# Attention constants built at the end of the scan stage, its last sequence in halves, and the first loads of two stages ahead of their barriers

**Profiler page.** The page is one execution under the profiler, slowest core; times in us unless marked ns, Lnnn a source line. Parts: engine busy times, 40 slices in busy tenths (PEclk is TensorE's granted clock), DMA queues, the critical chain, the costliest instruction groups (busy, mean ns, idle before and its releaser), DMA issues. The chain is left out here.

```text
span 852.6 us, 12224 instructions
## 1 busy us (share of the span) xinstructions
PE 630.7 (74%) x2800; PEld 377.8 (44%) x2800; DVE 690.8 (81%) x1380; ACT 427.8 (50%) x907; POOL 632.7 (74%) x445
## 2 busy tenths in 40 slices
PE   2578696796796895895895766728989985299880
PEld 1233242442432532442443323316877774199780
DVE  4598999999999999999999999505888887157774
ACT  1657447457456465465465543215454541067761
POOL 3769789699699699799799799341566666228887
PEclk9879889899998899898898999959999995589995
DMA  6334534444344344244344341031222331576640
GB/s 175 144 112 166 150 115 136 148 124 151 136 136 160 113 160 151 98 160 151 102 156 151 119 159 55 13 56 44 76 75 70 91 118 37 172 241 219 223 152 23
DMA packets 60005, 107.44 MB, mean 126 GB/s; under 512 B 12760, under 2 KB 34470, under 8 KB 59954
## 3 DMA queue, kind: packets, MB, share of 16 engines
q1 hardware_dynamic: 56594, 99.96, 36.6%
q0 software_dynamic: 2784, 6.37, 2.1%
q10 hardware_dynamic: 576, 0.53, 0.2%
HBM read 82.86 MB, written 11.57 MB: 111 GB/s over the span
## 5 line engine op out<-in xcount | busy, mean ns | idle before, releaser
L348 POOL TENSOR_TENSOR hc<-hb,cR 128x1024 f32<-128x1024 f32 x128 | 299.8, 2353 | 60.1 <-DVE hb L620 57.1
L735 PE MATMUL pY<-hc,ident 128*128 128x512 f32 x512 | 257.5, 641 | 52.1 <-POOL hc L348 49.8
L456 ACT ACTIVATE pA<-delta,aneg 128x512 f32 (+1 forms) x256 | 173.9, 691 | 165.9 <-DVE hb L620 153.4
L735 PEld LDWEIGHTS pY<-hc,ident 128*128 128x128 f32 x512 | 99.8, 203 | 201.4 <-issue 114.1
L620 DVE TENSOR_TENSOR_SCAN hb<-pA,bt 128x512 f32<-128x512 f32 x144 | 167.3, 1203 | 0.3
L620 DVE TENSOR_TENSOR_SCAN hb<-pA,btp 128x512 f32<-128x512 f32 x112 | 135.6, 1211 | 10.3 <-ACT pA L456 8.9
L341 POOL TENSOR_TENSOR btp<-dtu,bR 128x1024 f32<-128x1024 f32 x56 | 131.9, 2356 | 5.7 <-ACT dtu L422 5.7
L608 DVE TENSOR_TENSOR bt<-pU,bR 128x1024 f32<-128x1024 f32 x72 | 86.3, 1199 | 1.2 <-ACT dtu L422 1.2
L694 PE MATMUL pre<-xnT,wtap 128*128 (+1 forms) x128 | 64.2, 651 | 3.2 <-DVE delta L574 2.1
L1160 ACT ACTIVATE a_pr<-a_pS,a_nmx 128x128 f32<-128x128 f32 x128 | 34.7, 382 | 33.6 <-DVE a_nmx L1253 33.6
L1711 ACT ACTIVATE m_hT<-m_pH,m_w1s 128x128 f32<-128x128 f32 x156 | 42.6, 381 | 13.4 <-PE m_pH L1750 13.4
(11 more groups left out here) (199 smaller groups left out, 1071.1 us busy)
## 6 DMA issues: line engine op xcount, KB each, us to landing
bR<-bc_rows SPq DMA_DIRECT2D x64, 512.0 KB, 4.7
cR<-bc_rows SPq DMA_DIRECT2D x64, 512.0 KB, 3.9
m_w1s<-w1x SPq DMA_DIRECT2D x39, 322.0 KB, 3.2
m_rows<-ysort SPq DMA_DIRECT2D x39, 130.0 KB, 2.5
x_grouped<-x SPq DMA_DIRECT2D x64, 32.0 KB, 1.9
a_xg<-x_grouped SPq DMA_DIRECT2D x16, 128.0 KB, 2.1
w1x<-in_L_ffn_W SPq DMA_DIRECT2D x8, 256.0 KB, 3.5
w<-in_L_ffn_W SPq DMA_DIRECT2D x8, 256.0 KB, 3.9
```

The source lines that it names most:

```text
L348: nc.gpsimd.tensor_tensor(hc[:, n % HCB], hb[:, n % 4], cR[:, n // 2 % RQ, n % 2].unsqueeze(1).to_broadcast([P, H, L]), ALU.mult).then_inc ...
L456: nc.scalar.activation(pA[:, h], at(delta, i, off=h * L), ACT.Exp, scale=aneg[:, h, n:n + 1]).then_inc(s_a, 1)
L735: mm = nc.tensor.matmul(pY[:, h], ident[:], hc[:, n % HCB, h], start=(n == 0), stop=False)
```

**Starting point.**

| | before |
|---|---|
| median of 3 runs | 854.33 us |
| the profiled execution's own time | 854.37 us |
| its span, first to last instruction | 852.6 us |
| TensorE matmul busy | 630.7 us (74%) |
| VectorE busy | 690.8 us (81%) |
| ScalarE busy | 427.8 us (50%) |
| GpSimd busy | 632.7 us (74%) |
| mean granted TensorE clock | 0.886 |

**Computes.**

```python
def reference(x, ...):                    # x: 8 sequences x 512 tokens x 128
    x = layernorm(x + mamba(x))           # mamba itself adds x once more
    return layernorm(x + ffn(x))

def mamba(x):
    x_ssm, z = split(layernorm(x) @ W_in)            # 256 channels each
    u = silu(causal_conv(x_ssm, 4 taps))
    dt_low, B, C = split(u @ W_x)
    delta = softplus(dt_low @ W_dt + b_dt)
    for t in tokens:                                 # 16 states for each channel
        h = exp(delta * A) * h + delta * B * u
        y = sum(h * C, states)
    return x + ((y + u * D) * silu(z)) @ W_out

def ffn(x):
    y = layernorm(x + attention(x)) * g1 + be1       # 4 heads of 32, over the 8 sequences of one token position
    return layernorm(y + experts(y)) * g2 + be2      # 8 experts, the best one per token, relu, 512 wide
```

**Patch.** The mask, the routing constants, the transposed weights and the folded bias are made at the end of the scan stage, in its block, and the small block after it is gone. The mask is made by two VectorE operations from an iota instead of fifteen selects on GpSimd. The skip term is summed at state 0 instead of state 15, in every sequence. In the last sequence the last state product is made in halves by GpSimd and VectorE, the gate runs in halves, each token tile has its own place in PSUM and its own signal for the statistics, the normalisation is done by VectorE from mean and rstd (ScalarE did it from a shift), and the stores are issued by two queues. SyncE issues the attention's first two loads of x ahead of the barrier, and the experts' first weights and rows ahead of the next one. In the attention's last step the ranks of the step before are taken ahead of the logits. Two buffers share memory with others (the conv taps with `yg`, `x1` with part of `xall`).

```diff
@@ scan stage, SyncE and ScalarE: stores, first loads of x
-                for g in range(GT):
+                for g in range(0, GT, 2 if s == NS - 1 else 1):
                     sp.dma_start(x1_g[:, g, ...], x1[g * TT:(g + 1) * TT]).then_inc(s_x1d, 16)
...
             sp.wait_ge(s_x1d, 16 * GT * NS)
+            for k in range(2):
+                sp.dma_start(aw["xg"][:, k], x1_d[bass.ds(2 * k, 2)].rearrange("g p d -> p g d")).then_inc(aw["s_xg"][k], 16)
@@ GpSimd, end of the last sequence
-                    product_hc(i, N - 1)
+                    nc.gpsimd.tensor_tensor(hc[:, (N - 1) % HCB, 0], hb[:, (N - 1) % 4, 0], cR[:, (N - 1) // 2 % RQ, (N - 1) % 2],
+                                            ALU.mult).then_inc(s_hc, 1)
+            aw["pool"](pool)
             rstd_out(NS - 1)
+            nc.gpsimd.tensor_tensor(aw["dbe"][:], aw["be2b"][:], aw["cstb"][:], ALU.subtract).then_inc(aw["s_mk"], 1)
@@ ScalarE, end of the last sequence
-            normalise_out(NS - 1)
+            nc.scalar.mul(aw["bqs"][:], aw["bq"][:, 0:1], ATTENTION_SCALE).then_inc(aw["s_cc"], 1)
+            nc.scalar.copy(aw["wT"][:].rearrange("p j d -> p (j d)"), pA[:, 0]).then_inc(aw["s_wc"], 1)
+            nc.scalar.copy(aw["wgT"][:], pA[:, 1, 0:aw["E"]]).then_inc(aw["s_wc"], 1)
+            act.wait_ge(s_x1, NS * T)
+            for g in range(1, GT, 2):
+                nc.scalar.dma_start(x1_g[:, g, ...], x1[g * TT:(g + 1) * TT]).then_inc(s_x1d, 16)
+            nc.scalar.copy(aw["cstb"][:], pA[:, 1, 256:256 + DM]).then_inc(aw["s_cc"], 1)
@@ VectorE, end of the last sequence
-            gate(NS - 1)
+            last_hc()
+            aw["vector"](dve)
+            last_gate()
             token_stats_out(NS - 1)
-            mean_shift(NS - 1)
+            last_normalise()
+            nc.vector.tensor_tensor(aw["cst"][:], pA[0:1, 1, 128:128 + DM], aw["bor"][:], ALU.add).then_inc(aw["s_cc"], 1)
...
+            def last_hc():
+                nc.vector.tensor_tensor(hc[:, (N - 1) % HCB, 1], hb[:, (N - 1) % 4, 1], cR[:, (N - 1) // 2 % RQ, (N - 1) % 2],
+                                        ALU.mult).then_inc(s_hh, 1)
+            def last_gate():
+                dve.wait_ge(s_hl, 1)
+                nc.vector.tensor_tensor(yg[:, 1], pY[:, 1], zs[:, 1], ALU.mult)
+                dve.wait_ge(s_hu, N * NS)
+                nc.vector.tensor_tensor(yg[:, 0], pY[:, 0], zs[:, 0], ALU.mult).then_inc(s_yg, 1)
+            def last_normalise():
+                for t in range(T):
+                    nc.vector.tensor_scalar(x1[:, t], tile_out(NS - 1, t), mv2[:, t, 0:1], rstd2[:, t:t + 1],
+                                            ALU.subtract, ALU.mult).then_inc(s_x1, 1)
@@ TensorE
-                    if n == N - 1:
-                        mm = nc.tensor.matmul(pY[:, h], dmat[:, h], at(u, i, off=h * L), start=False, stop=True)
+                    if n == 0:
+                        mm = nc.tensor.matmul(pY[:, h], dmat[:, h], at(u, i, off=h * L), start=False, stop=False)
...
+            for j in range(4):
+                nc.tensor.transpose(pA[:, 0, j * P:(j + 1) * P], aw["wnat"][:, j], ident[:]).then_inc(aw["s_wt"], 1)
+            nc.tensor.transpose(pA[:, 1, 0:aw["E"]], aw["wgn"][:], ident[0:aw["E"], 0:aw["E"]]).then_inc(aw["s_wt"], 1)
+            nc.tensor.matmul(pA[0:1, 1, 128:128 + DM], aw["bq"][:, 2:3], aw["wT"][:, 3], start=True, stop=True).then_inc(aw["s_cp"], 1)
+            nc.tensor.matmul(pA[:, 1, 256:256 + DM], aw["ones"][0:1, :], aw["cst"][0:1, :], start=True, stop=True).then_inc(aw["s_cp"], 1)
@@ constants: pool_constants (six iotas, memsets, tri) and vector_constants
+        nc.vector.tensor_scalar(mk_i[:], mk_i[:], TT - 1, None, ALU.bitwise_and).then_inc(s_const, 1)
+        for g in range(2):
+            nc.vector.tensor_scalar(aw["mask"][:, g], mk_i[:], 0.0, -BIG, ALU.is_gt, ALU.mult).then_inc(s_const, 1)
@@ attention, GpSimd
-            for d in range(-(S - 1), S):
-                nc.gpsimd.affine_select(out=mask[:], in_=mask[:], compare_op=ALU.not_equal, fill=0.0, base=TT * d,
-                                        pattern=[[0, G], [-1, P]], channel_multiplier=1).then_inc(s_mk, 1)
@@ attention, SyncE
-            for k in range(2):
-                load(k, k)
...
             zero_padding(sp, mybir.EngineType.SP, 0)
+            sp.wait_ge(s_eid, 1)
+            es = shared["two_pairs"](eid_i, 0, mybir.EngineType.SP, E - 1)
+            sp.wait_ge(s_ew, 16 * shared["NEW"])
+            for m in range(2):
+                shared["load_w1"](sp, m, es[2 * m:2 * m + 2])
+            sp.wait_ge(s_row, 2)
+            starts = shared["two_pairs"](trow_i, 0, mybir.EngineType.SP, SPARE + (NT - NG - 1) * P)
+            for k in range(U):
+                sp.wait_ge(s_sc4[k], scattered(NQ // U))
             sp.wait_ge(s_pad, 16 * (E + 1))
+            for m in range(2):
+                shared["load_rows"](sp, m, starts[2 * m:2 * m + 2])
@@ attention, VectorE
+                if i == NQ + 1:
+                    ranks_of(i)
+                    place_of(i, k, q)
...
-                if fourth:
+                if fourth and i != NQ + 1:
@@ experts, SyncE
-            for n in range(0, NTP, 2):
+            for n in range(2, NTP, 2):
```

More of the change, by code:

```diff
@@ L142, in build_mamba @@
         s_id = sem("pool_consts")
-        s_gate = sem("gate_passed")
+        s_gate = aw["s_gate"]
+        s_hh = sem("half_of_last_hc_ready")
+        s_hl = sem("half_of_last_sum_ready")
         s_z = sem("pads_zeroed")
@@ L216, in rows_loaded, with tile_out @@
             return 16 * (N // 2 // RQ * i + n // 2 // RQ + 1)
+        def tile_out(i, t):
+            if isinstance(i, int) and i == NS - 1:
+                return (pre, pU)[t // 2][:, t % 2, 0:DM]
+            return pre[:, 0, t * DM:(t + 1) * DM]
+        assert T == 4
         a_bias = [sb(f"a_bias{k}", [P, 1]) for k in range(4)]
@@ L586, in token_stats_out @@
             def token_stats_out(i):
-                dve.wait_ge(s_o, i + 1)
                 for t in range(T):
-                    nc.vector.bn_stats(st2[:, t], pre[:, 0, t * DM:(t + 1) * DM]).then_inc(s_st2, 1)
+                    if isinstance(i, int) and i == NS - 1:
+                        dve.wait_ge(s_o, i + 1 + t)
+                    elif t == 0:
+                        dve.wait_ge(s_o, i + 1)
+                    nc.vector.bn_stats(st2[:, t], tile_out(i, t)).then_inc(s_st2, 1)
                 dve.wait_ge(s_st2, T * (i + 1))
@@ L723, in out_proj @@
                     tok = slice(t * P, (t + 1) * P)
-                    nc.tensor.matmul(pre[:, 0, tok], ident2[:], xall[:, bass.ds(i * T + t, 1)].rearrange("p o d -> p (o d)"),
+                    dst = tile_out(i, t)
+                    nc.tensor.matmul(dst, ident2[:], xall[:, bass.ds(i * T + t, 1)].rearrange("p o d -> p (o d)"),
                                      start=True, stop=False)
                     for h in range(H):
-                        mm = nc.tensor.matmul(pre[:, 0, tok], yg[:, h, tok], wout[:, h], start=False, stop=(h == H - 1))
-                mm.then_inc(s_o, 1)
+                        mm = nc.tensor.matmul(dst, yg[:, h, tok], wout[:, h], start=False, stop=(h == H - 1))
+                    if t == T - 1 or (isinstance(i, int) and i == NS - 1):
+                        mm.then_inc(s_o, 1)
             def sum_states(i, n):
@@ L783, in _ @@
             body(NS - 1, last=True)
-            for n in range(N - LAG, N):
+            for n in range(N - LAG, N - 1):
                 sum_states(NS - 1, n)
+            sum_last()
             out_proj(NS - 1, (s_x1, T * (NS - 1)))
+            pe.wait_ge(aw["s_w"], 16 * N_ATTENTION_WEIGHTS)
+            pe.wait_ge(s_h, H * N * NS)
+            for j in range(4):
+                nc.tensor.transpose(pA[:, 0, j * P:(j + 1) * P], aw["wnat"][:, j], ident[:]).then_inc(aw["s_wt"], 1)
+            nc.tensor.transpose(pA[:, 1, 0:aw["E"]], aw["wgn"][:], ident[0:aw["E"], 0:aw["E"]]).then_inc(aw["s_wt"], 1)
+            pe.wait_ge(aw["s_wc"], 2)
+            nc.tensor.matmul(pA[0:1, 1, 128:128 + DM], aw["bq"][:, 2:3], aw["wT"][:, 3], start=True, stop=True).then_inc(aw["s_cp"], 1)
+            pe.wait_ge(aw["s_cc"], 2)
+            pe.wait_ge(aw["s_mk"], 6)
+            nc.tensor.matmul(pA[:, 1, 256:256 + DM], aw["ones"][0:1, :], aw["cst"][0:1, :], start=True, stop=True).then_inc(aw["s_cp"], 1)
 I32 = mybir.dt.int32
@@ L800, in wait_if, with attention_weights, sb, sem @@
     eng.wait_ge(s, i * per + c)
[L803 to L808, removed]
+def attention_weights(nc, ctx, DM, E, NG, NT, S, L):
+    CAP = NG * P + P
+    ROW = 2 * DM + 4
+    TT = P // S
+    def sb(name, shape, dt=F32):
+        return ctx.enter_context(nc.sbuf_tensor(name, shape, dt))
+    def sem(name):
+        return ctx.enter_context(nc.semaphore(name))
+    aw = {
+        "E": E,
         "ident": sb("ident", [P, P]),
@@ L817, in attention_weights @@
         "be2b": sb("a_be2b", [P, DM]),
```

(93 more changed lines are left out.)

171 lines of the change are left out of this document (75 added, 96 removed).

**Predicted.** The prediction took latency chains at the two stage borders, with no engine the limit, as where the change acts: 13.8 + 4.0 + 0.5 = 18.3 us sooner, nothing for the scan loop, giving 836.0 us, range 831.5 to 841.0.

**Effect.** New time over old: 0.9761, so faster.

The changed kernel took 833.83 us, the median of 4 runs (832.23 to 833.95), against 854.84 us (853.85 to 855.94) for the kernel before in the same comparison: 21.0 us less, a ratio of 0.9761 with a 95% interval of 0.9738 to 0.9784 (the ratio is not that of the two medians, 0.9754; by it the gain is 20.4 us). The profiled execution took 832.23 us with a span of 830.5 us. It is the shortest of the four; the other three have spans of 832.0 to 832.2 us, so single microseconds of one trace are not taken for more than they are.

The account below looks back on a forecast made before the run.

Parts of the forecast that it names:

- The border is a chain of latencies, and leaving links out moves everything after it: Border from scans to attention: no engine is the limit, everything later waits; first projections near 559.4, 13.8 us sooner.
- Gate's end against the last scan's end: End of last sequence: product in halves on two engines and skip term summed at the start end the gate 2.8 us sooner.
- From there to the last store's issue: After the last gate: statistics per tile, normalise without shift and two store queues take about 3 us more off.
- From there to the first query and key matmuls: After the last store's issue: its landing, the early load of x, a transpose and a copy need about 5.4 us.
- VectorE's constants ahead of the last gate do not matter: End of last sequence: the gate still ends 2.8 us sooner although VectorE makes constants ahead of it.
- The experts' loads ahead of the second barrier give 4.0 us: Second border: weights load while scatters land, rows leave before the barrier; SyncE still reads registers serially; 4.0 us.
- Ranks ahead of the last logits give 0.5 us: Second border: ranks taken ahead of the last logits were counted as 0.5 us.
- The scan's loop moves its skip matmuls only, and TensorE has slack there, so nothing is counted: Scan loop: only the skip matmuls move and TensorE has slack, so no gain was counted.
- The strongest way to slower, the skip term holding up the product buffers in every sequence,: Scan loop, eight sequences: costs VectorE 3 us each, 24 us against 18.3, giving 860.0 us; slower by over 0.2%: chance 0.02.

**Why the time came out as predicted, and which steps did not hold.**

The main cause of the gain is the border between the scan stage and the attention. From the end of the last scan to the attention's first query and key matmuls it was 31.95 us and is 17.53 us, 14.4 of the 21.0 us. That border repeats well: with only the experts' loads put back, far behind it, it took 17.54 us. All of it was a chain with no engine full (from 541.00 to 573.20 before, GpSimd, the busiest, worked for 11.88 of 32.20 us), and its links, each changed by itself, give in the traces:

| link | shown by | us |
|---|---|---|
| fifteen mask selects on GpSimd replaced by VectorE operations | this alone in the kernel before | 4.1 |
| halves, statistics by tile and a second store queue in the last sequence | undone in the changed kernel | 3.6 |
| weight transposes and folded bias ahead of the barrier | undone in the changed kernel | 2.5 |
| two skip matmuls gone from ahead of the last gate | this alone in the kernel before | 1.7 |
| x loads issued ahead of the barrier | undone in the changed kernel | 0.5 |

They sum to 12.4 us. The other 2.0 us are close to two links that were not tried by themselves: the small block of constants that is gone with its barrier (1.88 us from its first instruction at 561.65 to the attention's first load issue at 563.53 before), and the normalisation on VectorE (from the gate's end to the last store's issue 11.12 us before, and 10.78 in the changed kernel with the last product, gate, statistics and stores whole again and this normalisation kept: 0.3 us). Of the mask the time gives a verdict too: with only the mask moved to VectorE the kernel before took 848.83 us against 852.84, a ratio of 0.995 (0.9935 to 0.9966).

Step by step:

- *The border is a chain of latencies, and leaving links out moves everything after it.* Right. The prediction said 13.8 us; the two traces show 14.4. Gate's end against the last scan's end: 2.8 us forecast, 3.0 measured. From there to the last store's issue: 3 us forecast, 2.7 measured. From there to the first query and key matmuls: 5.4 us forecast, 4.6 measured, where it was 13.3 before.
- *VectorE's constants ahead of the last gate do not matter.* Right: they end at 539.49, and hold the gate's first half back by 0.1 us at most (it starts at 539.59, 0.14 us after its matmuls' end at 539.45). The second half, with which the gate ends, starts at 540.35, 0.04 us after its matmuls' end at 540.31.
- *The experts' loads ahead of the second barrier give 4.0 us.* Right in size, in part by luck: undone, the way from the finished expert table to the first output matmul grew from 18.69 to 22.49 us, 3.8 us (it took 18.05 to 18.69 us in the four traces with these loads ahead, 21.52 to 22.49 in the four with them behind). Only 1.6 us of that is the earlier start of the first hidden-layer matmuls, which the forecast argued from. In the rest, the second set of sixteen follows the first 1.0 us sooner and takes 1.95 us instead of 3.41, as the clock had come back to 1.00 by then; the forecast had no such term. SyncE's serial register reads are still there: its last chain before the first row load runs from 712.60 to 717.40, four weight loads and then the reads of the row table.
- *Ranks ahead of the last logits give 0.5 us.* Missed: 0.2 us of them are left. From the copy of the last logits to the first step of the padding table the chain is 0.8 us shorter (720.09 to 724.55 before, 701.56 to 705.26 after), but that copy came 0.6 us later against the first query and key matmuls; from those to the table of padding rows it was 151.57 us and is 151.39. The expert table is 0.6 us earlier, which gains nothing by itself: it is ready at 709.40, and SyncE, which reads it next, issues zero stores into the padding rows until 710.45. From the first query and key matmuls to the first output matmul the two traces gained 3.4 us where 4.5 had been summed.
- *The scan's loop moves its skip matmuls only, and TensorE has slack there, so nothing is counted.* This is the step that failed outright. With only the skip term moved from state 15 to state 0, the kernel before took 847.8 us against 852.84, 4.9 us less (3.2 to 6.5), of which 1.7 lie ahead of the last gate and about 3.2 (1.5 to 4.8) in the loop. TensorE is busy 391 of 500 us there, but it works in order: the skip matmuls (1.7 us) stood between the last sum and the next sequence's convolution, and VectorE, busy for 476 of the 500 us, waited 1.9 us for the sum and 2.2 us for the SiLU inputs that come from the convolution. Both waits are gone in every trace with the skip term first but one, where 0.5 us is left. The slack was also an average over two levels of the clock. With the skip term last, a sequence took 61.9 us where the granted clock was 1.00 at the last scan of the sequence ahead of it, and 62.7 to 64.2 us where it was 0.50 (four of six before, three of six with the mask alone changed). With the skip term first, in six traces, 20 of the 21 sequences behind a clock of 0.50 took 61.9 us as well, and one took 63.2. No run set the clock, so this tie is read from the traces and not tried.
- *The strongest way to slower, the skip term holding up the product buffers in every sequence,* had the sign wrong. With the skip term first GpSimd did wait for a product buffer, but once, for 2.4 us between 40 and 480 us, and VectorE's scans did not wait for GpSimd at all; the loop became shorter.

So the 18.3 us of the sum came out as 21.0 because 3.2 us (by the times) to 4.7 us (by the two traces) of the loop were not counted, and about 1 us of the second border was counted too high. The range held the time; the point of 836.0 was 2.2 us above it.

What stays open: the times of the single undone parts in the changed kernel (835.06 us with the weight transposes back, 834.91 us with the last sequence whole, 833.43 us with the loads of x back) do not part from 833.83 by more than their intervals, and lie less far from it than the table has. In the eight profiled executions of this case the attention behind the border, with the same work, varies by 3.2 us. The sizes in the table rest on one trace each, at a border that repeats well.

**What to carry to other kernels.**

Slack on an engine says nothing about the place of its work: an engine that is 78% busy still delays the busiest one if an early operand stands in its queue behind the sum that ends the round, and its slack has to be counted at the lower clock too, where nearly all of this cost arose. So put work whose operands are ready early at the start of a round. At a border between stages, write down the chain from the last useful result of one stage to the first of the next; constants that depend on nothing, an extra block and its barrier, and a single store queue are links that can each be taken out, and they add up. Where two parts of a chain end close together, making one earlier (here the expert table) gains nothing until the other (the issue of the padding's stores, by the engine that reads the table) moves too.

**What was not expected of the hardware.**

- VectorE's half of the last product took 1.28 us beside GpSimd's, where its gate of the same size took 0.69 us (the gate reads one operand from PSUM, the product both from SBUF). GpSimd's half ran from 536.10 to 537.37, VectorE's from 536.64 to 537.92, and in the three other traces with the halves it took 1.26 or 1.27 us. Two operands in SBUF do not explain it alone: a VectorE product of 320 columns with both in SBUF took 0.49 us (at 707.58, beside an indirect store that GpSimd issued). The halves' gain was 1.5 us at the gate's start (4.56 us after the last scan when whole, 3.04 in halves) and 1.3 at its end. The Trainium skill, page "SBUF — State Buffer", section "SBUF: two separate sides", says that a VectorE operation with two SBUF inputs and a GpSimd operation that reads SBUF take a shared port pair in turn, the first for its whole length. The trace agrees as far as it goes: VectorE's half began second and ended 0.55 us behind GpSimd's end (0.55 to 0.56 in the three others), not far from the gate's 0.69 us. No run here did the half with GpSimd idle.
- The kernel before is not one number. Its scans ended at 541.23 us in one trace and at 538.45 in another, of the run that changed only the mask behind them, with the waits of VectorE on TensorE's order at 4.1 and 2.3 us; 2.0 us of the difference lie between the first and the last scan, where four sequences in one and three in the other followed a clock of 0.50. Its 19 runs lie between 850.12 and 855.61 us. The attention, with the same work from the first query and key matmuls to the table of padding rows, took between 151.4 and 154.6 us in the eight profiled executions.
- The granted TensorE clock was 0.50, the lower of its two levels (1.2 GHz), at the second border of both kernels: before from 715 to 733 us, where TensorE was busy for 2.09 of 18 us, and on until 751 (9.05 of the 18 us from 733). Sixteen hidden-layer matmuls took 3.62 us there and 1.95 us once it was 1.00 (2.4 GHz). In the changed kernel's trace the second set already ran at 1.95 us (725.96), in the trace of before only the third did (752.87). It was so in all eight traces: the second set took 1.95 to 2.04 us in the four with the experts' loads ahead of the barrier, and 3.41 to 3.62 in the four with them behind.
